# Projections and attention in one program, last value tiles after the first scores; GpSimd multiplies the gate/up weights by their scales

**Profiler page.** The page is one execution under the profiler, slowest core; times in us unless marked ns, Lnnn a source line. Parts: engine busy times, 40 slices in busy tenths (PEclk is TensorE's granted clock), DMA queues, the critical chain, the costliest instruction groups (busy, mean ns, idle before and its releaser), DMA issues.

```text
span 1808.3 us, 21305 instructions
## 1 busy us (share of the span) xinstructions
PE 1734.2 (96%) x7944; PEld 1428.4 (79%) x7944; DVE 1084.0 (60%) x1472; ACT 577.5 (32%) x934; POOL 585.2 (32%) x597
## 2 busy tenths in 40 slices
PE   8996899978998999999999999999999999999997
PEld 7885778857887777878888888888888888888885
DVE  7564676755777776555667877777654324532332
ACT  4221342323522222223433333233242223323332
POOL 4233234662445655452234444454100000000111
PEclk9998999999999999999999999999999999999999
DMA  6655445584445555434424445344553336434344
GB/s 229 205 213 175 148 147 178 219 293 146 161 149 185 183 188 185 169 140 157 166 102 159 171 151 201 140 171 179 175 160 100 116 118 190 146 117 151 126 146 157
DMA packets 107398, 298.94 MB, mean 165 GB/s; under 512 B 13109, under 2 KB 13329, under 8 KB 100896
## 3 DMA queue, kind: packets, MB, share of 16 engines
q1 hardware_dynamic: 82944, 207.52, 32.7%
q0 software_dynamic: 23920, 86.91, 14.5%
q10 hardware_dynamic: 432, 3.15, 0.5%
HBM read 211.48 MB, written 86.32 MB: 165 GB/s over the span
## 4 chain that ended last, share of the span: by engine, by line
PE 70%; DMA 6%; DVE 5%; POOL 5%; issue 4%; ACT 1%; SPq 0%; DVEq 0%; ACTq 0%; POOLq 0%
PE ps L88 23%; PE ps L90 23%; PE ps L89 23%; DMA d_q<-q_gate 2%; DMA d_q<-q_up 2%; DVE d_val L151 1%; PE ps L1041 1%; PE ps L764 1%; DVE c_s L997 1%; DMA c_xe<-x_scratch 1%; DMA xe_scratch<-c_xe 1%; POOL w_in L168 1%; DMA x_scratch<-b_x 1%; POOL d_sz L134 1%; POOL b_x L600 1%
## 5 line engine op out<-in xcount | busy, mean ns | idle before, releaser
L1394 DVE TENSOR_TENSOR e_h<-e_h 128x512 fp32r<-128x512 f32 (+1 forms) x176 | 121.7, 691 | 274.8 <-ACT e_h L1389 274.7
L88 PE MATMUL ps<-c_T,c_s 128*128 128x512 f32 x680 | 268.2, 394 | 14.2 <-DVE c_s L997 14.2
L88 PE MATMUL ps<-e_w,e_h 128*128 128x512 f32 (+1 forms) x704 | 276.2, 392 | 0.0
L89 PE MATMUL ps<-e_w,e_h 128*128 128x512 f32 (+1 forms) x704 | 273.9, 389 | 0.0
L90 PE MATMUL ps<-e_w,e_h 128*128 128x512 f32 (+1 forms) x704 | 273.9, 389 | 0.0
L89 PE MATMUL ps<-c_T,c_s 128*128 128x512 f32 x680 | 266.6, 392 | 0.0
L90 PE MATMUL ps<-c_T,c_s 128*128 128x512 f32 x680 | 265.9, 391 | 0.0
L1389 ACT ACTIVATE e_h<-e_h 128x512 fp32r<-128x512 f32 (+1 forms) x176 | 111.1, 631 | 313.0 <-DMA e_h<-hs 307.0
L88 PE MATMUL ps<-c_B,c_s 128*128 128x512 f32 x528 | 207.4, 393 | 1.9 <-DVE c_s L997 1.9
L90 PE MATMUL ps<-c_B,c_s 128*128 128x512 f32 x528 | 206.4, 391 | 0.0
L89 PE MATMUL ps<-c_B,c_s 128*128 128x512 f32 x528 | 206.4, 391 | 0.0
(11 more groups left out here) (157 smaller groups left out, 3061.0 us busy)
## 6 DMA issues: line engine op xcount, KB each, us to landing
c_wf<-w_in SPq DMA_DIRECT2D x42, 1024.0 KB, 7.0
e_h<-hs SPq DMA_DIRECT2D x168, 256.0 KB, 3.1
w_in<-d_val POOLq DMA_DIRECT2D x48, 448.0 KB, 8.1
hs<-c_h SPq DMA_DIRECT2D x84, 256.0 KB, 2.7
wd<-d_val POOLq DMA_DIRECT2D x22, 512.0 KB, 6.6
e_w<-wd SPq DMA_DIRECT2D x42, 256.0 KB, 4.3
a_x_f<-xT SPq DMA_DIRECT2D x32, 256.0 KB, 7.4
b_x<-x SPq DMA_DIRECT2D x16, 512.0 KB, 8.1
```

The lines of the kernel that those rows point to most:

```text
L88: pe.matmul(out, lhs[0], rhs[0], start=first, stop=False, skip_group_check=chained)
L89: pe.matmul(out, lhs[0], rhs[1], start=False, stop=False, skip_group_check=chained)
L1394: dve.tensor_tensor(self.h[s][0:rows, 1, :], self.h[s].bitcast(F32)[0:rows, 1, :], self.h[s].bitcast(F32)[0:rows, 0, :], ALU.subtract).the ...
```

**Timings so far.**

| what | value |
| --- | --- |
| time, median of three | 1815.86 us |
| the profiled execution: time, span | 1810.1 us, 1808.3 us |
| mean granted TensorE clock | 0.986 of full speed |
| TensorE matmuls busy | 1734.2 us (96%) |
| VectorE busy | 1084.0 us (60%) |
| GpSimd busy | 585.2 us (32%) |
| ScalarE busy | 577.5 us (32%) |

**Computes.**

```python
x = L0_attn_x                                             # (1, 2048, 1024), float32
qkv = einsum('bsc,cf->bsf', x, Wqkv) + bqkv               # q, k, v: 256 columns each
attn = softmax(einsum('bqd,bkd->bqk', q, k) / sqrt(256))  # 2048 x 2048
x = layernorm(x + einsum('bqk,bkd->bqd', attn, v) @ Wo + bo)
# gate, up: 1024 -> 2752, down: 2752 -> 1024, each from 4-bit integers in groups of 128 rows
W = (w4 - (z4[g_idx] + 1)) * scales[g_idx]
h = silu(x @ Wg) * (x @ Wu)
out = layernorm(x + h @ Wd)
```

**Modification.** The projections no longer form a block of their own: each engine's part is called ahead of attention in the same block, with semaphores in place of the block's end. In the last chunk the values of two of the four token tiles are made before the scores; the other two follow the fourth score tile of attention's first chunk. Wo, bo and x are loaded once the last values' low parts are there, and Wo is split at key tile 8 instead of before the first. Wqkv is loaded and split as two tensors, q/k first. Attention now takes 20 units instead of 17, with a piece of one at key tiles 5, 6, 8, 9, 11, 12, 14 and 15; gate/up's first half takes 16 over eleven columns instead of 19 over ten. Beside gate/up, VectorE masks or centres at most one unit per product, and GpSimd does the multiplication by the scales (the units of down too).

```diff
-UNITS_QKV, UNITS_EARLY = 12, 29
+UNITS_QKV, UNITS_EARLY = 12, 32
...
-    def scale(self, dve, u):
+    def scale(self, eng, u):
         width = self.place(u)[3]
-        dve.wait_ge(self.centred, u + 1)
+        eng.wait_ge(self.centred, u + 1)
         val = self.val[u % 3][:, 0:width]
-        dve.tensor_tensor(out=val, in0=val, in1=self.sz[u % 2][:, 0:width], op=ALU.mult).then_inc(self.scaled, 1)
+        eng.tensor_tensor(out=val, in0=val, in1=self.sz[u % 2][:, 0:width], op=ALU.mult).then_inc(self.scaled, 1)
...
-def phase_qkv(nc, d, ps, keep, sem, dq):
+def projections(nc, d, ps, keep, sem, dq):
...
-    w_lo = m.put("a_w_lo", [P, KT, 3 * HEAD], F32R)
-    x_f32 = m.put("a_x_f32", [P, KT, CHUNK], F32)
+    w_hi, w_lo = m.put("a_w_hi", [P, KT, 2 * HEAD], F32R), m.put("a_w_lo", [P, KT, 2 * HEAD], F32R)
+    wv_hi, wv_lo = m.put("a_wv_hi", [P, KT, HEAD], F32R), m.put("a_wv_lo", [P, KT, HEAD], F32R)
...
+    def sync(sp):
+        for k in range(KT):
+            sp.dma_start(x_f32[:, k, :], x_src[k][:, 0:CHUNK]).then_inc(x_in[k], 16)
+            sp.dma_start(w_f32[:, k, 0:2 * HEAD], w_src[k][:, 0:2 * HEAD]).then_inc(w_in[k], 16)
+        for k in range(KT):
+            sp.dma_start(w_f32[:, k, 2 * HEAD:3 * HEAD], w_src[k][:, 2 * HEAD:3 * HEAD]).then_inc(wv_in, 16)
...
+                    act.activation(x_hi[:, k, :], x_f32[:, k, :], ACT.Copy).then_inc(xhi_done, 1)
+            for t in range(TT if c < CHUNKS - 1 else TT // 2):
+                value_hi(act, c, t)
+
+    def value_hi(act, c, t):
+        act.wait_ge(v_done, TT * c + t + 1)
+        act.activation(v_hi[:, c * TT + t, :], v_f32[:, t, :], ACT.Copy).then_inc(vhi_done, 1)
+
+    def late_scalar(act):
+        for t in range(TT // 2, TT):
+            value_hi(act, CHUNKS - 1, t)
...
+            last = c == CHUNKS - 1
+            if c and not last:
+                units(4 * (c - 1) + 2)
+            values(dve, c, range(TT // 2 if last else TT))
+            if last:
+                units(4 * (c - 1) + 2)
+
+    def values(dve, c, tiles):
+        for t in tiles:
+            dve.wait_ge(v_ready, TT * c + t + 1)
+            if c:
+                dve.wait_ge(vlo_done, TT * (c - 1) + t + 1)
+            dve.tensor_tensor(v_f32[:, t, :], ps[:, value_bank(c, t), 0:HEAD], bias_v[:, :], ALU.add).then_inc(v_done, 1)
+        for t in tiles:
+            dve.wait_ge(vhi_done, TT * c + t + 1)
+            dve.tensor_tensor(v_lo[:, c * TT + t, :], v_f32[:, t, :], v_hi[:, c * TT + t, :].bitcast(F32),
+                              ALU.subtract).then_inc(vlo_done, 1)
+
+    def late_vector(dve):
+        values(dve, CHUNKS - 1, range(TT // 2, TT))
...
+            if c < CHUNKS - 1:
+                value(pe, c, range(TT))
+            else:
+                value(pe, c, range(TT // 2))
+
+    def value_bank(c, t):
+        return 4 + t if c < CHUNKS - 1 or t < TT // 2 else t - 1
+
+    def value(pe, c, tiles):
+        for k in range(KT):
+            pe.wait_ge(wvlo_done, k + 1)
+            for t in tiles:
+                if k == 0 and c:
+                    pe.wait_ge(v_done, TT * (c - 1) + t + 1)
+                tok = slice(t * P, (t + 1) * P)
+                mm = three_pass(pe, ps[:, value_bank(c, t), 0:HEAD], (x_hi[:, k, tok], x_lo[:, k, tok]),
+                                (wv_hi[:, k, :], wv_lo[:, k, :]), k == 0, k == KT - 1)
+                if k == KT - 1:
+                    mm.then_inc(v_ready, 1)
+            if k < KT - 1:
+                mm.then_inc(x_used, 1)
+
+    def late_tensor(pe):
+
+        value(pe, CHUNKS - 1, range(TT // 2, TT))
+
+    return Projections(sync, gpsimd, scalar, vector, tensor, late_scalar, late_vector, late_tensor,
+                       q_out, v_ready, v_done, qklo_done, vlo_done, vhi_done)
 
...
+    def sync(self, sp, proj, gu):
         d = self.d
+
+        sp.wait_ge(proj.q_out, 16 * CHUNKS)
+        sp.wait_ge(proj.vlo_done, NKEY)
         sp.dma_start(self.wo_f32[:, :, :], d["Wo"].rearrange("(h p) n -> p h n", p=P)).then_inc(self.wo_in, 16)
...
         u0 = UNITS_QKV
+        dq.finish(pool, u0, u0 + 2)
         pool.wait_ge(self.wo_in, 32)
         add_bo(0)
-        dq.finish(pool, u0, u0 + 7)
+        dq.finish(pool, u0 + 2, u0 + 8)
         rstd(0)
-        dq.finish(pool, u0 + 7, u0 + 10)
+        dq.finish(pool, u0 + 8, u0 + 12)
         add_bo(1)
-        dq.finish(pool, u0 + 10, u0 + 12)
+        dq.finish(pool, u0 + 12, u0 + 14)
         rstd(1)
-        dq.finish(pool, u0 + 12, u0 + 15)
+        dq.finish(pool, u0 + 14, u0 + 18)
         add_bo(2)
         for n in range(TT):
             self.xe_sums(pool, n, self.xe[n % 2])
-        dq.finish(pool, u0 + 15, UNITS_EARLY)
+            if n in (1, 2):
+                dq.finish(pool, u0 + 17 + n, u0 + 18 + n)
         rstd(2)
         gu.sums_first(pool, 0)
         gu.sums_last(pool, 0)
         add_bo(3)
...
-                for h in range(HT):
-                    act.activation(self.wo_hi[:, h, :], self.wo_f32[:, h, :], ACT.Copy).then_inc(self.wohi_done, 1)
+                proj.late_scalar(act)
             if c < CHUNKS - 1:
...
                 act.activation(self.pt_hi[:, k % 4, :], ps[:, self.pt_bank(k), :], ACT.Copy).then_inc(self.pthi_done, 1)
+                if c == 0 and k == 8:
+                    act.wait_ge(self.wo_in, 32)
+                    for h in range(HT):
...
-            if c:
+            if c == 0:
+                proj.late_vector(dve)
+            else:
                 for t in range(TT):
                     add(c - 1, t)
             for k in range(NKEY):
                 low(c, k)
-                if c == 0 and k == 2:
+                if c == 0 and k == 10:
                     for h in range(HT):
                         dve.wait_ge(self.wohi_done, h + 1)
                         dve.tensor_tensor(self.wo_lo[:, h, :], self.wo_f32[:, h, :], self.wo_hi[:, h, :].bitcast(F32),
                                           ALU.subtract).then_inc(self.wolo_done, 1)
                 elif c and 1 <= k < 1 + TT:
                     statistics(c - 1, k - 1)
-                elif c < CHUNKS - 1 and k in (5, 6, 9, 10, 13, 14):
+                elif c < CHUNKS - 1 and k in (5, 6, 8, 9, 11, 12, 14, 15):
                     fill()
...
             for t in range(TT):
+                if t == 0 and c == 0:
+                    pe.wait_ge(proj.qklo_done, 4 * CHUNKS)
+                if t == 1 and c == 0:
+                    pe.wait_ge(proj.v_done, NKEY - TT // 2)
...
                 mm.then_inc(self.scores_ready, 1)
-            if c:
+            if c == 0:
+                pe.wait_ge(self.exp_done, 3)
+                proj.late_tensor(pe)
+            else:
                 if c == 1:
                     pe.wait_ge(self.wolo_done, HT)
                 pe.wait_ge(self.exp_done, TT * c + 3)
...
             for k in range(NKEY):
+                if c == 0:
+                    pe.wait_ge(proj.vlo_done, k + 1)
                 pe.wait_ge(self.ptlo_done, NKEY * c + k + 1)
...
-            more, columns = UNITS_IN - UNITS_EARLY, 10
+            more, columns = UNITS_IN - UNITS_EARLY, 11
             return range(UNITS_EARLY + (j - 1) * more // columns, UNITS_EARLY + j * more // columns) if 1 <= j <= columns else range(0)
...
-                attn.xe_store(sp, TT + j - 13, self.xe)
-            if h == 0 and 12 <= j < 12 + TT:
-                n = TT + j - 12
+                n = TT + j - 13
                 if n == TT:
                     self.dq.all_stored(sp, UNITS_IN)
...
-            if h == 0 and 13 <= j < 13 + TT:
-                self.attn.xe_sums(pool, TT + j - 13, self.xe)
+            if h == 0 and 14 <= j < 14 + TT:
+                self.attn.xe_sums(pool, TT + j - 14, self.xe)
             for u in self.units(h, j - 2):
+                self.dq.scale(pool, u)
                 self.dq.finish(pool, u, u + 1)
             self.sums_last(pool, jj)
...
-            if name == "P1":
-                for u in self.units(h, jj % SLOTS - 1):
+            units = self.units(h, jj % SLOTS - (name in ("P1", "P6"))) if name else range(0)
+            for u in units[0:1]:
+                if name == "P2":
                     self.dq.mask(dve, u)
-            if name == "P6":
-                for u in self.units(h, jj % SLOTS - 1):
+                elif name == "P7":
                     self.dq.centre(dve, u)
-                    self.dq.scale(dve, u)
+            for u in units[1:2]:
+                if name == "P1":
+                    self.dq.mask(dve, u)
+                elif name == "P6":
+                    self.dq.centre(dve, u)
...
-        phase_qkv(nc, d, ps, keep, sem, dq)
         attn = Attention(nc, d, ps, keep, sem, dq)
...
             def _(sp):
-                attn.sync(sp, gu)
+                proj.sync(sp)
...
```

More of the change, by code:

```diff
@@ L1 @@
+from collections import namedtuple
 import numpy as np
@@ L232, in phase_qkv @@
     k_hi, k_lo, v_hi, v_lo = keep["k_hi"], keep["k_lo"], keep["v_hi"], keep["v_lo"]
```

(211 more changed lines are left out.)

26 lines of the change are left out of this document (16 added, 10 removed).

**Estimate beforehand.** TensorE was taken to bound the kernel, its matmuls busy for 96% of the span. The terms 13.6 + 4.7 + 1.5 + 12 - 4 = 27.8 us gave 1788 us, range 1776 to 1804.

**Outcome.** The edit saved 1.3% of the run time.

The changed kernel takes 1792.74 us, the median of four runs (1789.9 to 1796.92), beside 1816.01 us (1812.75 to 1820.59) of the kernel before: a ratio of 0.9872, 95% interval 0.9842 to 0.9902, or 23.3 us less. It lies in the range that was given (1776 to 1804), 4.7 us above the forecast.

The account below looks back on a forecast made before the run.

Parts of the forecast that it names:

- the block's end: End of the projections' block: it holds TensorE for 13.6 us, which go when scores follow the projections directly.
- The terms for the join: Projections into attention: about 18 us of TensorE waits gone, and at least another 1.5 us of work at half clock.
- the first wait on the softmax: Attention's first transposes: TensorE waits 4.7 us for the softmax, a gap the two late value tiles fill.
- the half clock after the pause: After the pause at the projections' end: 3.1 us of work at 0.50 clock, costing at least another 1.5 us.
- The term for gate/up: Gate/up: 12 us of the 16.1 us in ten TensorE waits for low parts, caused by VectorE, go.
- the attention output's sums: Gate/up: the rest of the 16.1 us of waits belongs to these sums, which only move by a column.
- that delay of the next unit's load: GpSimd's multiplication, about 3 us per unit, fits in its idle time but delays the next unit's load.
- 4 us of new stalls: Attention: three more units packed closer, and the first chunk's units behind a later load, cost 4 us.
- a later load of Wo and x: Attention's first chunk: its units stand behind this load, counted within the 4 us of new stalls.
- the estimate before: GpSimd's multiplication by the scales: about 3 us per unit, judged by its 1.59 us for 512 columns.

Follow-up runs that it names:

- the units alone: Kernel before, projections' block kept, with 20 units in attention, 16 over eleven columns in gate/up, spread, multiplied by GpSimd: 1805.39 us, ratio 0.9935.

**Why the prediction was right, and where its sum was wrong.**

**The main cause: the join.** The kernel became 23.3 us faster, and projections and attention in one program with the late value tiles do it alone: with that half only, the kernel took 1796.06 us, 22.6 us less than the kernel before beside it, and the whole change, at 1792.74 us, cannot be told from it by the intervals (0.9854 to 0.9905 and 0.9842 to 0.9902). In the trace TensorE no longer idles 13.6 us at the block's end, and attention's first transposes start 19.6 us earlier in the changed kernel. The parts of the join (the block's end, the late value tiles, the later load of Wo and x) were not run apart.

**The terms for the join were right, if a little small.** The prediction took 13.6 us for the block's end, 4.7 us for the first wait on the softmax and 1.5 us for the half clock after the pause: 19.8 us. The lead at the first transposes is 19.6 us in the changed kernel's trace, in which TensorE waited 1.9 us for the softmax a little earlier; in the traces of the four other kernels that were run with the join, with the same instructions up to there, it is 21.6 to 22.4. That it does not all reach the end is a matter of attention, below.

**The term for gate/up was right in size; what makes it is shown in part.** The prediction took 12 of the 16.1 us of waits for low parts and left the rest to the attention output's sums. So it came: the waits between 480 and 700 us fell from 12.3 to 0.2 us, those from 760 to 1000 us, where those sums are made, went from 3.8 to 5.4. But it credited the spread of the pieces over the products and the multiplication on GpSimd along with the smaller number of units. The multiplication is not needed: put back on VectorE, the waits were 3.5 us and the kernel took 1790.35 us, the same within its interval. In the traces VectorE waited for the loads of packed weights between 480 and 740 us, in the kernel before and hardly in the changed one (total us, times, longest):

```profile
DVE d_q L141 <- DMA d_q<-q_up: 13.3, 4, 4.5
DVE d_q L141 <- DMA d_q<-q_gate: 12.5, 4, 4.4
```

```profile
DVE d_q L143 <- DMA d_q<-q_up: 1.4, 2, 0.7
...
DVE d_q L143 <- DMA d_q<-q_gate: 0.7, 1, 0.7
```

That is 25.8 us with 19 units in ten columns and 2.1 with 16 spread over eleven. With 19 units spread over eleven columns and multiplied by GpSimd it was 3.3 us, so the smaller number is not needed for that; TensorE's waits were 16.6 us all the same, as VectorE then waited 10.7 us ahead of the subtraction of the zeros, behind GpSimd's multiplication and the gather that follows it. The prediction named that delay of the next unit's load and gave it no price. Whether 19 spread units multiplied by VectorE would wait was not run.

**The term that was wrong in size: "I take 4 us of new stalls" in attention.** Attention gave back 18.2 us: of the 19.6 us of lead at the first transposes, 1.4 are left when the reloaded tokens are turned into place for gate/up. The runs divide it. From the first transposes to that turn it takes 225.1 us in the kernel before, 230.7 with the join alone and its 17 units beside attention, 229.9 in the changed kernel with 17 units there again, and 243.3 in the changed kernel with its 20. So the join itself costs attention 5.6 us, and the three more units 12.6. That is nearly the size of what gate/up saves by the second half: the stretch from the turn to down takes 906.9 us in the kernel with the join alone and 891.2 us in the changed one. The second half of the change mostly moves time from one stage to another. In attention TensorE's waits for low parts of the probabilities were 8.3 us with the join alone and 13.9 in the changed kernel, those for the softmax 0.3 and 4.9. Of these, 7.9 us stand in the last chunk (320 to 390 us) where the join alone has 1.1: there VectorE's mask of a unit, beside GpSimd's bias addition, took 6.46 us, and 2.30 with 17 units. Pieces of units kept away from the bias additions were not run.

**A cost that was foreseen for the wrong reason.** The prediction expected the first chunk's units to wait behind a later load of Wo and x. What held the first chunk was GpSimd's addition of Wo's bias, 11.47 us long: in the kernel before it ran beside the first scores, where VectorE has gaps (2.30 us of idle time ahead of the second row maximum); with the later load of x it runs beside the first values, where VectorE forms a low part every 1.8 us. There mask, centre, multiplication and Wo's low part took 2.41, 2.69, 3.12 and 3.91 us, and without the addition 0.68, 1.08, 1.09 and 2.35 us; TensorE waited 3.5 us and then ran at half clock (0.50 and 0.52 in two stretches of 5 us). With that addition cut to 8 columns of the first chunk's tokens the kernel took 1785.21 us, 7.5 us less than the changed one.

**Some luck in the number.** By the traces the terms come to 19.6 - 18.2 + 12.1 (gate/up) = 13.5 us, not 27.8. The median lies only 4.7 us above the forecast because the medians differ by 10.1 us more than the traces, and no term of the prediction stands for that.

**What stays open.** The traces of before and after differ by 13.2 us and the medians by 23.3: the profiled execution of before was 5.9 us under its kernel's median, that of after 4.2 us over. What the other executions spend more or less was not seen in a trace. Their mean granted clock is known: of the fifteen runs of the kernel before that were timed beside the experiments, those at 0.985 and 0.986 took 1813.1 to 1814.0 us, those at 0.982 to 0.984 took 1816.8 to 1820.5, and the profiled one had 0.986; the joined kernels ran at 0.987 to 0.992. Whether the clock made those times, or longer waits made both, no run shows. Nor is it shown why the units alone save 13.2 us by the medians and 5.2 us by their trace, while on top of the join they save nothing that can be measured, or perhaps 5.7 us where VectorE keeps the multiplication (1790.35 us beside 1796.06, with intervals that overlap).

**What to carry to other kernels.**

In this kernel the end of a block of instructions was worth its wait and the slow stretch behind it: with work of both sides following on TensorE without one, 22.6 us were saved by the medians, even past a later wait of 16 us, whose own chain starts earlier as well. Moving side work from one stage to another is only a gain where the receiving engine has room: price it by the waits of both stages, and check it with the move undone alone. A GpSimd operation was not free for VectorE here, so look at what a later load pushes together: a long GpSimd addition that slid from a stage where VectorE idles into one where it is tight cost about 7.5 us. And one pair of traces can show half of a gain that the medians show whole.

**What the hardware showed that was not expected.**

In these traces VectorE's mask, centre, multiplication and Wo's low part, whose operands all lie in SBUF, stretched, or stood, beside GpSimd's bias additions; the low parts of the probabilities and the row maxima, which read PSUM, did not. Beside the bias addition of the third chunk, a mask that alone takes 0.68 us took 6.46 us in the changed kernel, from 344.05 us until half a microsecond after GpSimd's four additions ended:

```profile
344.05 6.46 DVE L143 TENSOR_SCALAR d_q<-d_q,shift 128x896 uint8<-128x896 uint8 x1
```

```profile
340.54 9.47 POOL L648 TENSOR_TENSOR b_x<-b_x,b_bo 128x1024 f32<-128x1024 f32 x4
```

The mask beside the addition before it took 4.20 us, and with the join alone the same two masks took 2.31 and 2.30 us: all of them ended half a microsecond after the last of the four additions, so the mask that starts earlier stands longer. The low part of the probabilities at 183.90 us, with one operand in PSUM, took 0.68 us between two stretched operations, and the row maximum at 341.66 us took its usual 2.29 us inside the bias addition. The Trainium skill, "SBUF — State Buffer", section "Who interferes with whom", says that a VectorE instruction with two SBUF inputs contends with a GpSimd instruction that reads SBUF, and that a tensor_scalar can take the shared port pair, whose loser stands for the whole instruction. These lines agree, with 0.68 us against 6.46 for the mask, and 814 ns against 1200 for gate/up's subtractions; but the mask stood through the rest of the series and not through one addition of 2.4 us.

GpSimd's multiplication of 128x960 elements took 2.26 to 2.72 us, where VectorE took 1.16; the estimate before was about 3.
